# Down projection of the expert layers as three one-pass products, with split operands

## The edit

The down product of a unit is computed as the hidden ones are: low weights by high hidden values, high by high, and high by low, each a one-pass product of type fp32r. ScalarE makes the high part of the hidden values of each unit (`high_hidden`) and, in the first pair of each stage, of each expert's down weights (`high_down`). VectorE subtracts to get the low part of the hidden values (`low_hidden`), except for the last chunk of each expert, which GpSimd does (`low_of_last`); GpSimd also makes the low part of the down weights, in the first pair. TensorE computes the down product of unit g - 4 after the hidden products of unit g. The split hidden values have five slots; the slot of the unsplit ones is free again once the low part is made. The buffers lie over the scratch space of the other stages.

```diff
--- before.py
+++ after.py
@@ -142,8 +142,6 @@
         rk = sb("rk", [P, NT * 64 * 2])
         rs = sb("rs", [P, 6, NT, 8])
         XP = sb("XP", [P, NSEQ, SEQ + 2])
-        SCR = sb("SCR", [P, 11 * J * CAUSAL + CAUSAL + SEQ])
-        SCR16 = SCR[:].bitcast(BF16)
 
         ROWS = sb("ROWS", [P, 3, G, TOK], F32R)
         HIGH = sb("HIGH", [P, 3, TOK], F32R)
@@ -151,6 +149,14 @@
         RWHI = sb("RWHI", [P, NT, 8], F32R)
         RW = sb("RW", [P, NT, 16])
         MAXHI = sb("MAXHI", [P, NT, H], F32R)
+
+        M_ROWS = 10 * TOK + 2 * E0 * len(CH0) * D
+        SCR_SIZE = 11 * J * CAUSAL + CAUSAL + SEQ
+
+        with nc.sbuf_tensor("SCR", [P, SCR_SIZE], F32) as SCR:
+            SCR16 = SCR[:].bitcast(BF16)
+        M_SPACE = sb("M_SPACE", [P, SCR_SIZE - M_ROWS])
+        SPLIT = sb("SPLIT", [P, M_ROWS], F32R)
 
         def scr(a, *shape):
             n = int(np.prod(shape))
...
@@ -369,9 +380,10 @@
         o_pr, o_prT = ([scr(k * O_SIZE + i * TOK, NT * SEQ) for k in range(2)] for i in (3, 5))
         o_oT = [scr(k * O_SIZE + 7 * TOK, TOK) for k in range(2)]
 
-        m_sg = scr(0, 3, TOK)
-        m_hid = scr(3 * TOK, 3, TOK)
-        m_yT = scr(6 * TOK, TOK)
+        m_sg, m_hid = (M_SPACE[:, 3 * i * TOK:3 * (i + 1) * TOK].rearrange("p (a b) -> p a b", a=3) for i in range(2))
+        m_yT = M_SPACE[:, 6 * TOK:7 * TOK]
+        m_hidhi, m_hidlo = (SPLIT[:, 5 * i * TOK:5 * (i + 1) * TOK].rearrange("p (a b) -> p a b", a=5) for i in range(2))
+        m_dhi, m_dlo = (SPLIT[:, 10 * TOK + i * 8 * 3 * D:10 * TOK + (i + 1) * 8 * 3 * D] for i in range(2))
 
         rows_flat = ROWS[:].rearrange("p a g t -> p (a g t)")
         m_hthi_t, m_htlo_t = ([rows_flat[:, (2 * k + i) * TOK:(2 * k + i + 1) * TOK] for k in range(2)] for i in range(2))
@@ -760,6 +772,10 @@
             else:
                 AT_STATS, AT_APPLY, AT_TURN, AT_SPLIT, AT_LOGITS, AT_PROBS, AT_ROUTE, AT_ROUTES = 2, 4, 5, 6, 7, 8, 9, 13
             source = XALL if first else YALL
+
+            def by_vector(g):
+                return g // nch * (nch - 1) + g % nch
+
             clear()
             with nc.Block() as block:
 
@@ -823,12 +839,22 @@
 
                     def down(g):
 
-                        pe.wait_ge(m_h, g + 1)
                         u = g % nu
                         if u == 0 and g:
                             pe.wait_ge(m_yt, g // nu)
                         m = ch[u % nch][1]
-                        mm(bank(5), w(pre + "_down", u * D, D, rows=m), m_hid[0:m, g % 3, :], start=(u == 0), stop=(u == nu - 1)).then_inc(m_down, 1)
+                        if g < nu and g % nch == 0:
+                            pe.wait_ge(m_dl, g // nch + 1)
+                        hi, lo = m_hidhi[0:m, g % 5, :], m_hidlo[0:m, g % 5, :]
+                        whi, wlo = m_dhi[0:m, u * D:u * D + D], m_dlo[0:m, u * D:u * D + D]
+                        pe.wait_ge(m_hh, g + 1)
+                        mm(bank(5), wlo, hi, start=(u == 0), stop=False)
+                        mm(bank(5), whi, hi, start=False, stop=False)
+                        if g % nch == nch - 1:
+                            pe.wait_ge(m_hp, g // nch + 1)
+                        else:
+                            pe.wait_ge(m_hl, by_vector(g) + 1)
+                        mm(bank(5), whi, lo, start=False, stop=(u == nu - 1)).then_inc(m_down, 1)
 
                     def turn_output(p):
 
@@ -853,9 +879,9 @@
                             weigh(g // nch)
                         elif g == 1:
                             weigh(0)
-                        if g >= 2:
-                            down(g - 2)
-                        if p and u == 3:
+                        if g >= 4:
+                            down(g - 4)
+                        if p and u == 4:
                             turn_output(p - 1)
                         if p + 1 < NPAIR:
                             if u == AT_TURN:
@@ -864,8 +890,8 @@
                                 logits(p + 1)
                             if u == AT_ROUTES:
                                 turn_routes(p + 1)
-                    down(NPAIR * nu - 2)
-                    down(NPAIR * nu - 1)
+                    for g in range(NPAIR * nu - 4, NPAIR * nu):
+                        down(g)
                     turn_output(NPAIR - 1)
 
                 @block.scalar
@@ -878,6 +904,19 @@
                         if ge >= 2:
                             act.wait_ge(m_gu, (ge - 1) * nch)
                         A(m_whi[ge % 2][:, 0:2 * hid], w(pre + "_gu", ge % 8 * 2 * hid, 2 * hid), ACT.Identity).then_inc(m_hi, 1)
+
+                    def high_down(e):
+
+                        a = e * nch * D
+                        A(m_dhi[:, a:a + nch * D], w(pre + "_down", a, nch * D), ACT.Identity).then_inc(m_dh, 1)
+
+                    def high_hidden(g):
+
+                        m = ch[g % nch][1]
+                        act.wait_ge(m_h, g + 1)
+                        if g >= 5:
+                            act.wait_ge(m_down, g - 4)
+                        A(m_hidhi[0:m, g % 5, :], m_hid[0:m, g % 3, :], ACT.Identity).then_inc(m_hh, 1)
 
                     def take_ht(p):
 
@@ -905,6 +944,7 @@
                     take_ht(0)
                     probabilities(0)
                     high(1)
+                    high_down(0)
                     for g in range(NPAIR * nu):
                         p, u = g // nu, g % nu
                         m = ch[u % nch][1]
@@ -914,13 +954,17 @@
                         A(m_sg[0:m, g % 3, :], PS[0:m, 1 + g % 2, :], ACT.Silu).then_inc(m_silu, 1)
                         if g == 1:
                             take_routes(0)
-                        if p and u == 1:
+                        if g:
+                            high_hidden(g - 1)
+                        if p and u == 3:
                             act.wait_ge(m_down, p * nu)
                             if p >= 2:
                                 act.wait_ge(m_y, p - 1)
                             A(m_yT, bank(5), ACT.Identity).then_inc(m_yt, 1)
                         if u % nch == 0 and 1 <= g // nch < 8 * NPAIR - 1:
                             high(g // nch + 1)
+                        if u % nch == nch - 1 and g // nch < 7:
+                            high_down(g // nch + 1)
                         if p + 1 < NPAIR:
                             if u == AT_TURN:
                                 take_ht(p + 1)
@@ -928,6 +972,7 @@
                                 probabilities(p + 1)
                             if u == AT_ROUTES:
                                 take_routes(p + 1)
+                    high_hidden(NPAIR * nu - 1)
                     act.wait_ge(m_down, NPAIR * nu)
                     act.wait_ge(m_y, NPAIR - 1)
                     A(m_yT, bank(5), ACT.Identity).then_inc(m_yt, 1)
@@ -1000,9 +1045,21 @@
                         if e >= skip:
                             dve.wait_ge(m_wb, (8 - skip) * p + e - skip + 1)
                             then(TT(gate, gate, PS[0:m, 6 + e % 2, :], ALU.mult))
-                        if g >= 3:
-                            dve.wait_ge(m_down, g - 2)
+                        if g >= 3 and (g - 3) % nch == nch - 1:
+                            dve.wait_ge(m_hp, (g - 3) // nch + 1)
+                        elif g >= 3:
+                            dve.wait_ge(m_hl, by_vector(g - 3) + 1)
                         TT(m_hid[0:m, g % 3, :], gate, PS[0:m, 3 + g % 2, :], ALU.mult).then_inc(m_h, 1)
+
+                    def low_hidden(g):
+
+                        if g % nch == nch - 1:
+                            return
+                        m = ch[g % nch][1]
+                        dve.wait_ge(m_hh, g + 1)
+                        if g >= 5:
+                            dve.wait_ge(m_down, g - 4)
+                        TT(m_hidlo[0:m, g % 5, :], m_hid[0:m, g % 3, :], m_hidhi[0:m, g % 5, :].bitcast(F32), ALU.subtract).then_inc(m_hl, 1)
 
                     def add_output(p):
 
@@ -1026,7 +1083,9 @@
                         p, u = g // nu, g % nu
                         if g >= 2 or not first:
                             gated(g)
-                        if p and u == 4:
+                        if g:
+                            low_hidden(g - 1)
+                        if p and u == 5:
                             add_output(p - 1)
                         if p + 1 < NPAIR:
                             if u == AT_STATS:
@@ -1047,12 +1106,23 @@
                                 rank(p + 1)
                             if u == AT_ROUTE + 3:
                                 routes(p + 1)
+                    low_hidden(NPAIR * nu - 1)
                     add_output(NPAIR - 1)
 
                 @block.gpsimd
                 def _(pool):
                     pool.wait_ge(loaded[1] if first else later_loaded, 16)
                     inverse_deviation(pool, 0)
+
+                    def low_of_last(ge):
+
+                        g = ge * nch + nch - 1
```

(19 more changed lines are left out.)

## What the kernel has to compute

```python
def _expert(x, wg, wu, wd):
    return silu(x @ wg) * (x @ wu) @ wd
```

## The kernel as it stood

| what | value |
|---|---|
| median time of 3 runs | 2280.62 us (2277.34 to 2282.05) |
| time of the profiled execution, and its span | 2278.59 us, 2276.7 us |
| TensorE products busy (PE) | 1919.4 us, 84% of the span |
| VectorE busy (DVE) | 1542.1 us, 68% |
| ScalarE busy (ACT) | 1056.1 us, 46% |
| GpSimd busy (POOL) | 385.9 us, 17% |
| down products, L831, 640 records for 320 products | 342.9 us |
| hidden products, L811, L812, L813 | 366.7, 257.6 and 258.7 us |

### One profiled run, no edit

How to read it: one execution, slowest core, us unless ns; L and a number is a source line. 1 busy time by engine, 2 the same in 40 slices (tenths; PEclk the granted TensorE clock), 3 DMA queues, 4 the chain that set the end, 5 groups by cost and what they waited for, 6 DMA issues and landing times. The chain is left out here.

```text
span 2276.7 us, 29278 instructions
## 1 busy us (share of the span) xinstructions
PE 1919.4 (84%) x10328; PEld 1143.6 (50%) x10328; DVE 1542.1 (68%) x2906; ACT 1056.1 (46%) x1619; POOL 385.9 (17%) x304
## 2 busy tenths in 40 slices
PE   6699987699987775799979987888787759997999
PEld 4466655466653343456545643444444435654555
DVE  4466654466656997666456648999999956663665
ACT  3334423344422230144434438989898823443443
POOL 1122211122213651200022220000000020001222
PEclk9899997799996787599979996767687559997999
DMA  4000000000001000000000000000000000000000
GB/s 171 0 1 1 1 1 0 0 1 0 1 13 44 0 0 0 1 1 2 1 1 1 1 1 1 1 1 1 1 1 1 1 1 2 1 2 1 5 5 10
DMA packets 5086, 15.78 MB, mean 7 GB/s; under 512 B 208, under 2 KB 4304, under 8 KB 4432
## 3 DMA queue, kind: packets, MB, share of 16 engines
q1 hardware_dynamic: 4944, 13.91, 1.6%
HBM read 12.86 MB, written 1.05 MB: 6 GB/s over the span
## 5 line engine op out<-in xcount | busy, mean ns | idle before, releaser
L914 ACT ACTIVATE SCR<-PS 128x512 f32<-128x512 f32 x320 | 190.9, 597 | 482.6 <-PE PS L813 482.3
L1002 DVE TENSOR_TENSOR SCR<-SCR,PS 128x512 f32<-128x512 f32 (+1 forms) x296 | 203.2, 687 | 279.8 <-ACT SCR L914 266.3
L811 PE MATMUL PS<-ROWS 128*128 128x512 f32 (+1 forms) x640 | 366.7, 573 | 3.3 <-DVE SCR L1005 3.3
L831 PE MATMUL PS<-SCR,W 128*128 128x512 f32 (+1 forms) x640 | 342.9, 618 | 1.6 <-DVE SCR L1005 1.6
L1061 POOL TENSOR_TENSOR ROWS<-W,ROWS 128x704 fp32r<-128x704 f32 (+1 forms) x128 | 192.4, 1503 | 605.6 <-ACT ROWS L880 605.6
L813 PE MATMUL PS<-ROWS 128*128 128x512 f32 (+1 forms) x640 | 258.7, 404 | 0.0
L812 PE MATMUL PS<-ROWS 128*128 128x512 f32 (+1 forms) x640 | 257.6, 402 | 0.0
L1005 DVE TENSOR_TENSOR SCR<-SCR,PS 128x512 f32<-128x512 f32 x320 | 219.5, 686 | 51.5 <-ACT SCR L914 41.4
L487 POOL TENSOR_TENSOR rstd<-var,minus_half 128x2 f32<-128x2 f32 x96 | 66.0, 705 | 1105.6 <-DVE var L470 1105.4
L499 PE MATMUL PS<-SCR 128*32 128x256 f32 (+1 forms) x3072 | 188.7, 374 | 3.9 <-DVE YALL L1869 3.7
L1275 ACT ACTIVATE SCR<-PS 128x768 f32<-128x768 f32 x128 | 103.8, 811 | 147.2 <-PE PS L1178 146.2
(11 more groups left out here) (277 smaller groups left out, 3323.6 us busy)
## 6 DMA issues: line engine op xcount, KB each, us to landing
W<-in_w SPq DMA_DIRECT2D x1, 4418.0 KB, 15.3
W<-in_w SPq DMA_DIRECT2D x1, 3072.0 KB, 9.7
W<-in_w SPq DMA_DIRECT2D x1, 2106.0 KB, 19.7
W<-in_w SPq DMA_DIRECT2D x1, 1484.0 KB, 22.7
XALL<-in_x SPq DMA_DIRECT2D x4, 256.0 KB, 4.7
out<-XALL SPq DMA_DIRECT2D x4, 256.0 KB, 2.3
W<-in_w SPq DMA_DIRECT2D x1, 456.0 KB, 3.6
```

What stands on the lines that cost most here:

```text
L811: mm(o, m_whi[ge % 2][:, a:a + m], m_hthi_t[p % 2], start=True, stop=False)
L831: mm(bank(5), w(pre + "_down", u * D, D, rows=m), m_hid[0:m, g % 3, :], start=(u == 0), stop=(u == nu - 1)).then_inc(m_down, 1)
L914: A(m_sg[0:m, g % 3, :], PS[0:m, 1 + g % 2, :], ACT.Silu).then_inc(m_silu, 1)
L1002: then(TT(gate, gate, PS[0:m, 6 + e % 2, :], ALU.mult))
```

## Expected

TensorE sets the pace before the change, but was not expected to stay the limit. Of 52 us saved 26 were left; 26 - 15 - 8 gave about 3 us gained, so 2278 us, range 2248 to 2308.

## Measured

New time over old: 1.0396, so slower.

The changed kernel takes 2371.57 us (median of 4 runs) against 2281.19 us for the kernel before on the same chip: a ratio of 1.0396, 95% interval 1.0375 to 1.0417. It is 90 us slower. Its profiled execution took 2371.5 us, with a span of 2369.7 us.

A forecast was written before the change was run, and what follows sets the result against it.

The forecast's parts named there:

- TensorE saves 0.16 us per unit: Expert stages: three one-pass down products take 0.69 us instead of 0.86; 52 us saved over 320 units if TensorE stayed the limit.
- Half of the 52 us is lost to VectorE and the low weights: Routing units where VectorE falls behind, and the longer chain through ScalarE and GpSimd to the low weights; 26 us left.
- 118 to 130 us against 131: VectorE's estimated time per 56 units, 118 us uncontended and about 130 with waits, against 131 us that TensorE would need.
- the units of the routing: Units where VectorE was expected to fall behind; covered only within the half of the 52 us given up.
- the blocking of VectorE by GpSimd: VectorE's SBUF-only subtraction lasts 0.69 us alone, up to 1.65; a 196-element product of some 0.4 us took 1.26.
- The first pairs pay 15 us more: First pair: the last chunk's low part stands behind GpSimd's down-weight split; 1.2 us per expert for some 12 experts.
- The four stage ends get 2 us longer each: Ends of the four stages: about 2 us longer, 8 us subtracted from the gain.
- The way to the other side, at 2305 us: VectorE, blocked by GpSimd, paces three-unit pairs, low weights the two-unit ones; nothing won, about 2305 us; slower given 0.35.

## Looking back

### Why the prediction was wrong

The main cause of the 90 us is the subtraction that GpSimd got for each expert's last chunk. With that subtraction left out, and every other part of the change in place (TensorE's third product then takes the high part a second time), the kernel took 2285.4 us: 86 of the 90 us were gone. With a subtraction of the same size put in its place, for whose result nothing waits, it took 2353.1 us. So 68 us are the price of keeping GpSimd busy and 18 us of what waits for its result. The parts of the change act on each other: with VectorE's new subtractions left out instead, 20 us came back. And 2285.4 us is still no gain over the 2281.2 us before. TensorE's saving of 52 us was used up there as well, as its waits in the four stages were 85 us instead of 42 and the time lost to half clock 25 us instead of 14.

How a busy GpSimd costs TensorE time is seen in the timelines. While GpSimd subtracts, VectorE's additions, products and normalisations on SBUF alone are held up: a sum of 196 elements per partition took 1.34 us and ended 0.2 us behind GpSimd's operation, and 0.36 us where the operation was left out. Summed over the expert stages, VectorE's operations that touch no PSUM, without the new subtractions and the statistics, took 116 us before, 154 after, 132 without GpSimd's new operation, and 165 with the subtraction for whose result nothing waits. These are the operations that prepare the next pair of sequences. TensorE meets their results at two fixed places in its list, where it takes the next pair's normalised tokens and its routes, and waits there, in the middle pairs of a stage for 3.5 us at one of the two; these waits grew from 27 to 71 us. With the two places moved one or two units later in TensorE's list and all work kept, the kernel took 2330.4 us: 41 us came back. What is held up on VectorE also delays the hidden values behind it in VectorE's list; TensorE's waits for these grew from 5 to 27 us.

The Trainium skill, page "SBUF — State Buffer", section "Who interferes with whom", says that VectorE and GpSimd share one pair of SBUF ports and that it is an exclusive lock, held by the one that starts first. The trace agrees: 1.34 us against 0.36 us.

The second price is TensorE's clock. After a wait of 3.5 us the granted clock was 0.50 for 8 us (1.2 GHz of 2.4), and products started 0.43 instead of 0.23 us apart; after a wait of 2.54 us at the same place it stayed at full clock. The time lost by products that start at this slow pace, the half-clock excess, grew from 14 to 55 us over the stages. With eight throw-away products ahead of each of these waits the kernel took 2332.9 us, 39 us less with more work, and the excess was 28 us. The page "TensorE: Matmul & The Clock Gate" of the Trainium skill, section "HAM oscillation — how this bites in real kernels", describes such a cycle, in which a wait (there for DMA) ahead of each stretch of products makes the stretch start at the low clock; the windows here agree, with 1.00 ahead of the wait and 0.50 behind it.

Point by point:

- *TensorE saves 0.16 us per unit (one chunk of one expert), 52 us in all, if it stays the limit.* Right. The last pair of sequences of each stage, with no next pair to prepare, became 3.8 us shorter over 23 intervals between units, and 2.5 us over 15, at full clock.
- *Half of the 52 us is lost to VectorE and the low weights.* This is the step that failed, in size and in kind: 26 us stood here, and with the 18 and 4 us of the next two points taken off, the loss was about 120 us (52 saved and 90 lost, less 22; an estimate from the times and traces). VectorE's work was summed over a stretch of a stage (118 to 130 us against 131) and looked as if it just fitted. The sum says nothing of the places where TensorE waits in its order: its waits grew from 42 to 118 us over the stages, 44 us of this at the two hand-overs of the next pair, and the half clock added 41 us that stood in no term. In the profile TensorE has no wait for the low weights. The prediction named the units of the routing as a place where VectorE falls behind, which the traces bear out, but it gave no sum for a wait there. The prediction had the blocking of VectorE by GpSimd in its rows and priced it as VectorE's busy time only. It also put VectorE's own subtractions first; without them the kernel still took 2351.4 us.
- *The first pairs pay 15 us more, as GpSimd's low part of the last chunk stands behind the split of the down weights.* Right in place and nearly in size: with the two swapped the kernel took 2353.6 us, 18 us less, and the first pairs of the stages with three units per expert went from 83.4 to 72.6 us.
- *The four stage ends get 2 us longer each, 8 us in all.* About half of that: from the last SiLU to the end of the span the last stage took 8.0 us before and 9.4 after, and all time outside the four stages (from the first SiLU of each to its last) grew by 4 us.
- *The way to the other side, at 2305 us, was VectorE, blocked by GpSimd, setting the pace of the three-unit pairs, and the low weights that of the others.* The blocking was right, the pacing was not: VectorE was busy 98.60 of 140 us, and what it was late with at fixed places cost the time. It was also priced as nothing won, not as time lost on top; the measured 2371.57 us lies outside the range given, 2248 to 2308 us.

Of the 68 us of occupation the traces put 25 us into TensorE's waits (from 85 us without GpSimd's subtraction to 110 us with the one for whose result nothing waits) and 20 us into half clock (25 to 45 us); the other 23 us are in neither sum and stay open. It was not tried what TensorE's saving is worth with both kinds of subtraction left out.

### What to carry to other kernels

Work for GpSimd is not free when VectorE has operations on SBUF alone: look at where these stand, and who waits for the result in order, before GpSimd gets another operation. A sum of busy times over a stage shows a limit of throughput; a loss at a hand-over is found by asking, for each place where the busiest engine waits in its order, what ends last there and how much slack it has now. If that engine is TensorE, a few us of new wait can cost as much again in half clock behind it: here 3.5 us of wait were followed by 8 us in which 19 products started where 36 fit.

### What the runs showed of the hardware that was not expected

TensorE did more work in less time: 192 throw-away products, put where it waited, made the kernel 39 us faster. At the place shown, the products behind kept 0.23 us instead of 0.43 us, and over the stages the half-clock excess fell by 27 us. And relieving VectorE did little: without its 192 subtractions (148 us of busy time) VectorE came earlier to its operations on SBUF and was held there by GpSimd: its older operations on SBUF alone took 172 us in the four stages, 154 with the subtractions in place, so that the same sum of two rows still took 1.34 us and TensorE still waited 3.19 us for the routes at that place.
